# Three products of zeros in each step of a Mamba scan, behind the dt projection

## The chip, the cores and the metric

The kernel runs on one Trainium2 chip with 8 NeuronCores. All cores run the same program on four images each and don't talk to each other. The time is that of one execution in microseconds on the device, from the slowest core. The engines of a core are called PE (TensorE, the matmuls; PEld is its weight load), DVE (VectorE), ACT (ScalarE), POOL (GpSimd) and SP (SyncE, which issues the DMAs here). Each runs its own list of instructions in order and waits on semaphores. PE's clock has two levels, 1.2 and 2.4 GHz, and the profile shows which was granted: 0.50 or 1.00.

## The reference

A tower of four layer pairs (attention and feed-forward in different forms) on 32 images of 96 x 96, in float32, 36 tokens of 192 channels per image. The part that matters is the last attention-like layer, a stack of 16 Mamba layers:

```
def mamba_layer(x, p):
    h = rmsnorm(x, nw)
    u, z = split(einsum('blh,ch->blc', h, in_w))          # 192 -> 2 x 384
    u = silu(causal_conv(u, cw, cb))                      # 4 taps
    dt_r, Bm, Cm = split(einsum('bli,ci->blc', u, xp_w))  # 48 + 16 + 16
    dt = softplus(einsum('blr,ir->bli', dt_r, dtw) + dtb)
    A = -exp(a_log)
    # per token: h = exp(dt * A) * h + dt * u * B ;  y = sum over 16 states of h * C
    y = selective_scan(u, dt, A, Bm, Cm, dp)              # + u * D
    return x + einsum('bli,hi->blh', y * silu(z), ow)
```

## The kernel before, in words

The four images of a core are 144 tokens. In the Mamba stage they are cut into two groups of 72 tokens, so the 16 layers make 32 steps. The 384 inner channels are three chunks of 128 partitions, side by side in 216 columns. The 16 states are eight units of two states.

For each unit, DVE multiplies dt * u by the B rows into PSUM (`drive`, L1749) and runs the scan along the tokens (`scan`, L1771). POOL multiplies the result by the C rows (`read_pool`, L1758). PE adds the two states into the y bank by a product with the identity, 128 x 216 in float32 (`sum_y`, L1792). PE also spreads the rows of B and C over 128 partitions (`fill`, L1679), which ACT copies for POOL (`copy_rows`, L1692). ACT makes the decays exp(dt * A).

The order on each engine is written out by hand, one list a step, and the steps overlap: while the scans of step s run, the projections of step s + 1 are made. On PE a step ends with the products for the next one: the low projection (L1568), B and C (L1595) and dt (L1587). After them stand the first fill of the next step, which waits for DVE's split of the B and C rows into bfloat16 parts (`m_parts`, L1615), and the y sums of units 5, 6 and 7 with the fills between them. The second kind of fill waits for ACT's copy out of its bank. When all y sums of a step are made, DVE multiplies them by silu(z) (`gate`, L1804). Then PE makes the skip product of the next step (L1784, into the y bank, so behind the gate), the out products (L1815), the mean of squares (L1413) and the u products of the next step (L1460). DVE adds the out products to x (`add_out`, L1823) and scales the u products (L1491); the taps of the convolution follow.

A float32 product stands in the trace as two matrix records with two weight loads. The y bank (`Y_BANK`, PSUM bank 4) is used in its first 216 columns (`:JW`). `skip_y` opens the sum there with start=True and every `sum_y` adds.

Of the kernel before, what the change touches and what calls it, by code (L numbers as in the profile page):

```python
# [87 lines left out]
def build(nc, a, out):  # L88
# [8 lines left out]
    def sb(stack, name, shape, dt=F32):  # L97
        return stack.enter_context(nc.sbuf_tensor(name, shape, dt))

    with ctx:  # L100
# [3 lines left out]
        ident = sb(ctx, "ident", [128, 128])  # L104
# [3 lines left out]
        ps = ctx.enter_context(nc.psum_tensor("ps", [128, 8, 512], F32))  # L108
# [1191 lines left out]
        def l3_mamba():  # L1300

            W = T // GROUPS
            JW = JC * W
# [7 lines left out]
            CONV_BANK, DT_BANK, ROW_RING, Y_BANK, DRIVE_RING, OUT_BANK = 0, 1, (2, 3), 4, (5, 6), 7  # L1311
# [4 lines left out]
            with ExitStack() as st:  # L1316
# [8 lines left out]
                u = sb(st, "m_u", [128, 2, JC, W])  # L1325
                zs = sb(st, "m_zs", [128, 2, JC, W])
                low = sb(st, "m_low", [DR + 1, W])
                first = sb(st, "m_first", [3 * BCR, W], BF16)
                rest = sb(st, "m_rest", [3 * BCR, W])
                second = sb(st, "m_second", [3 * BCR, W], BF16)  # L1330
# [11 lines left out]
                hid = sb(st, "m_hid", [128, 2, ST, JC, W])  # L1342

                weights = [S(f"m_weights_{i}") for i in range(SLOTS)]
                names = ("cleared", "norm_got", "pick_got", "picked", "a_exped", "a_set", "squared", "ms_made", "logged", "rstd_made", "normed",
                         "folded", "rstd_placed", "u_made", "u_scaled", "tapped", "u_clipped", "u_steps", "u_exped", "u_ready", "z_made", "z_clipped", "z_steps", "z_exped", "z_ready", "low_made", "low_copied", "bc_made",
                         "split1", "split2", "split3", "split4", "dt_made", "sized", "d_exped", "halved", "seried", "logged_dt", "softened",
                         "stepped", "dtu_made", "filled", "rows_copied", "driven", "pool_read",
# [1 line left out]
                sem = {n: S("m_" + n).sem for n in names}  # L1350
# [7 lines left out]
                def there(s):  # L1358
                    return 0 <= s < STEPS
# [55 lines left out]

                def mean_of():
                    return ps[:, OUT_BANK, KC * W:(KC + 1) * W]

                def z_of():
                    return ps[:, OUT_BANK, (KC + 1) * W:(KC + 1) * W + JW]  # L1420
# [161 lines left out]
                def dt_proj(pe, s):  # L1582
                    if not there(s):
                        return
                    pe.wait_ge(sem["low_copied"], s + 1)
                    for j in range(JC):
                        last = pe.matmul(chunk(DT_BANK, j), w_dt[:, slot(s), j * 128:(j + 1) * 128], low[:, :], start=True, stop=True)  # L1587
                    last.then_inc(sem["dt_made"], 1)
# [251 lines left out]
                with nc.Block() as block:  # L1840
                    @block.sync
                    def _(sp):
                        for layer in range(SLOTS, LAYERS):
                            sp.wait_ge(sem["added"], GROUPS * (layer - SLOTS + 1))
                            load_layer(sp, layer)


                    @block.gpsimd
                    def _(pool):
                        starts = decay[:, :, :, :, :].rearrange("p s n j (b t) -> p (s n j b) t", t=N)[:, :, 0:1]  # L1850
                        pool.memset(starts, 0.0)
                        pool.memset(low[:, :], 1.0).then_inc(sem["cleared"], 1)
                        for s in range(-3, STEPS):
                            read_pool(pool, s + 2, 3)
                            read_pool(pool, s + 2, 4)
                            exponents(pool, s + 2, 6)
                            exponents(pool, s + 2, 7)
                            read_pool(pool, s + 2, 5)
                            read_pool(pool, s + 2, 6)
                            read_pool(pool, s + 2, 7)  # L1860
                            exponents(pool, s + 3, 4)
                            read_pool(pool, s + 3, 0)
                            read_pool(pool, s + 3, 1)
                            exponents(pool, s + 3, 5)
                            read_pool(pool, s + 3, 2)

                    @block.tensor
                    def _(pe):
                        for s in range(-1, STEPS + 1):
                            fill(pe, s, 1)  # L1870
                            sum_y(pe, s - 1, 6)
                            fill(pe, s, 2)
                            sum_y(pe, s - 1, 7)
                            skip_y(pe, s)
                            out_proj(pe, s - 1)
                            fill(pe, s, 3)
                            sum_y(pe, s, 0)
                            mean(pe, s + 1)
                            fill(pe, s, 4)
                            u_proj(pe, s + 1)  # L1880
                            sum_y(pe, s, 1)
                            z_proj(pe, s + 1)
                            sum_y(pe, s, 2)
                            sum_y(pe, s, 3)
                            fill(pe, s, 5)
                            sum_y(pe, s, 4)
                            low_proj(pe, s + 1)
                            bc_proj(pe, s + 1)
                            dt_proj(pe, s + 1)
                            fill(pe, s + 1, 0)  # L1890
                            sum_y(pe, s, 5)

                    @block.scalar
                    def _(act):
                        act.preload_act_table_set(LOG_EXP_TABLES)
                        fold_norm(act, 0)
                        set_a(act, 0)
                        for s in range(0, STEPS + 1):
                            copy_rows(act, s - 1, 0)
                            decays(act, s - 1, 2)  # L1900
                            decays(act, s - 1, 3)
                            decays(act, s - 1, 4)
                            decays(act, s - 1, 5)
                            decays(act, s - 1, 6)
                            unit_decays(act, s - 1, 4)
                            decays(act, s - 1, 7)
                            square(act, s)
                            copy_rows(act, s - 1, 1)
                            root(act, s)
                            unit_decays(act, s - 1, 5)  # L1910
                            fold_norm_next(act, s)
                            exp_u(act, s)
                            unit_decays(act, s - 1, 6)
                            set_a_next(act, s)
                            copy_low(act, s)
                            unit_decays(act, s - 1, 7)
                            copy_rows(act, s - 1, 2)
                            exp_dt(act, s)
                            exp_z(act, s)
                            decays(act, s, 0)  # L1920
                            decays(act, s, 1)

                    @block.vector
                    def _(dve):
                        for s in range(-1, STEPS + 1):
                            add_out(dve, s - 1)
                            drive(dve, s, 4)
                            scan(dve, s, 3)
                            scan(dve, s, 4)
                            drive(dve, s, 5)  # L1930
                            scale_u(dve, s + 1)
                            scale_x(dve, s + 1)
                            taps(dve, s + 1)
                            clip_u(dve, s + 1)
                            drive(dve, s, 6)
                            scan(dve, s, 5)
                            silu_u(dve, s + 1)
                            drive(dve, s, 7)
                            scan(dve, s, 6)
                            split(dve, s + 1)  # L1940
                            clip_z(dve, s + 1)
                            series_dt(dve, s + 1)
                            soften(dve, s + 1)
                            scan(dve, s, 7)
                            dt_u(dve, s + 1)
                            silu_z(dve, s + 1)
                            drive(dve, s + 1, 0)
                            drive(dve, s + 1, 1)
                            scan(dve, s + 1, 0)
                            drive(dve, s + 1, 2)  # L1950
                            gate(dve, s)
                            scan(dve, s + 1, 1)
                            scan(dve, s + 1, 2)
                            drive(dve, s + 1, 3)
# [211 lines left out]
```

## Time and profile before

| | us |
|---|---|
| median of 3 runs (976.87 to 980.93) | 979.54 |
| profiled execution | 984.49 |
| its span, slowest core (core 1) | 982.7 |
| spans of the other cores | 966.8 to 974.3 |
| PE busy in the span | 789.2 |
| DVE busy in the span | 718.2 |
| ACT busy in the span | 551.9 |
| POOL busy in the span | 402.6 |

The profile is of one execution, on the slowest core. A busy PE isn't PE at its peak, since its products are pipelined and their ends are modelled. "Idle before" is the time in which an engine stood still ahead of a group of instructions, with what released it. The granted clock (PEclk) is a share of 2.4 GHz. The Mamba stage fills the span from about 280 us to 945 us.

### The profile page before, as it was taken

Reading aid. Unit: us, or ns where it says so; the run is one execution under the profiler, and the core shown is the slowest. Engines: PE = TensorE matmul, PEld = TensorE weight load, DVE = VectorE, ACT = ScalarE, POOL = GpSimd, SP = SyncE. Lnnn points to the kernel's source line nnn. Section 1 sums busy time; section 2 is a strip of 40 time slices with the busy share of each in tenths; the row PEclk is TensorE's granted clock in tenths of the full one; section 3 lists DMA queues with packets and bytes.
Section 4 is the critical chain, followed back from the end, with each engine's and each line's share of the span. In section 5 each row is a group of like instructions: output and inputs, shape, how many; then the busy total and the mean of one; then the engine's idle time right before and its main releaser. Section 6 shows DMA issues by size and latency. Waiting matters only on the chain. (4 is left out here: it accounts for less than half of the span.)

```text
span 982.7 us, 16999 instructions; the slowest of 8 cores (966.8 to 982.7 us)
## 1 busy us (share of the span) xinstructions
PE 789.2 (80%) x5386; PEld 684.0 (70%) x5386; DVE 718.2 (73%) x1709; ACT 551.9 (56%) x1722; POOL 402.6 (41%) x409
## 2 busy tenths in 40 slices
PE   4865768767668888888888888888887888888866
PEld 3655657656667777777777777768776777777745
DVE  2353324231167899999999999998999989999931
ACT  3132231223455567776677766777667776677621
POOL 1000000010034455556555655565655656555630
PEclk7756857555657788788888888987889878888865
DMA  8203223300000111011110110201112011000010
GB/s 200 68 1 113 67 52 107 102 1 1 1 0 1 26 34 59 1 58 30 31 59 1 59 30 30 59 2 58 27 34 59 1 59 29 31 1 1 1 35 5
DMA packets 17841, 37.67 MB, mean 38 GB/s; under 512 B 4471, under 2 KB 11920, under 8 KB 17528
## 3 DMA queue, kind: packets, MB, share of 16 engines
q1 hardware_dynamic: 17752, 36.59, 13.4%
q8 instruction: 43, 0.70, 0.3%
q14 instruction: 46, 0.38, 0.1%
HBM read 36.47 MB, written 0.11 MB: 37 GB/s over the span
## 5 line engine op out<-in xcount | busy, mean ns | idle before, releaser
L1758 POOL TENSOR_TENSOR m_hid<-m_hid,m_rows 128x432 f32<-128x432 f32 x256 | 279.8, 1098 | 268.2 <-DVE m_hid L1771 216.4
L1792 PE MATMUL ps<-m_hid,ident 128*128 128x216 f32 x1024 | 307.6, 441 | 1.8 <-POOL m_hid L1758 1.7
L1771 DVE TENSOR_TENSOR_SCAN m_hid<-m_decay,ps 128x432 f32<-128x432 f32 x256 | 261.2, 1041 | 0.8 <-ACT m_decay L1707 0.6
L1792 PEld LDWEIGHTS ps<-m_hid,ident 128*128 128x128 f32 x1024 | 220.3, 239 | 7.0 <-POOL m_hid L1758 2.8
L1707 ACT ACTIVATE m_decay<-m_dt,m_a_neg 128x70 f32<-128x70 f32 x768 | 196.8, 340 | 0.0
L1749 DVE TENSOR_TENSOR ps<-m_dtu,ps 128x432 f32<-128x432 f32 x256 | 150.8, 601 | 1.1
L1720 POOL TENSOR_TENSOR m_exponent<-m_dt,m_a_neg 128x432 f32<-128x432 f32 x128 | 116.4, 919 | 18.4 <-DVE m_dt L1654 18.4
L1679 PE MATMUL ps<-m_parts,m_pick 96*128 96x72 bf16 x1024 | 81.2, 225 | 43.4 <-DVE m_parts L1615 35.3
L1679 PEld LDWEIGHTS ps<-m_parts,m_pick 96*128 96x128 bf16 x1024 | 68.5, 118 | 66.2 <-DVE m_parts L1615 39.7
L1526 ACT ACTIVATE m_eu<-m_eu 128x216 f32<-128x216 f32 x32 | 12.3, 383 | 108.5 <-DVE m_eu L1517 108.5
L1732 ACT ACTIVATE m_decay<-m_exponent 128x420 f32<-128x420 f32 x128 | 69.0, 539 | 4.1 <-POOL m_exponent L1720 4.0
L267 POOL MEMSET at_v<- 72x408 f32 x3 | 1.3, 434 | 150.2 <-POOLq L126 150.2
L1460 PEld LDWEIGHTS ps<-m_hn,m_w_in 96*128 96x128 f32 x384 | 49.3, 204 | 15.1 <-issue 15.0
L1506 DVE SCALAR_TENSOR_TENSOR ps<-m_us,m_w_mid,ps 128x70 f32<-128x70 f32 (+2 forms) x288 | 59.0, 282 | 0.0
L1460 PE MATMUL ps<-m_hn,m_w_in 96*128 96x72 f32 x384 | 52.5, 290 | 6.0 <-DVE m_hn L1439 6.0
L1784 PEld LDWEIGHTS ps<-m_u,m_diag_d 128*128 128x128 f32 x192 | 27.6, 217 | 38.6 <-issue 38.6
L1460 PE MATMUL ps<-xn,m_w_in 96*128 96x72 f32 x384 | 52.9, 291 | 0.0
L1784 PE MATMUL ps<-m_u,m_diag_d 128*128 128x72 f32 x192 | 31.7, 308 | 23.8 <-DVE m_yz L1804 23.8
L1460 PEld LDWEIGHTS ps<-xn,m_w_in 96*128 96x128 f32 x384 | 49.1, 205 | 0.0
L1692 ACT ACTIVATE m_rows<-ps 128x432 f32<-128x432 f32 (+1 forms) x96 | 45.1, 469 | 1.8 <-PE ps L1679 1.8
L1815 PE MATMUL ps<-m_yz,m_w_scan 128*96 128x72 f32 x384 | 44.5, 274 | 0.5 <-DVE m_yz L1804 0.5
L1815 PEld LDWEIGHTS ps<-m_yz,m_w_scan 128*96 128x96 f32 x384 | 41.7, 190 | 1.1 <-DVE m_yz L1804 1.1
(279 smaller groups left out, 1171.8 us busy)
## 6 DMA issues: line engine op xcount, KB each, us to landing
m_w_in<-in_m_w_in SPq DMA_DIRECT2D x16, 576.0 KB
m_w_scan<-in_m_w_scan SPq DMA_DIRECT2D x16, 313.5 KB
m_w_mid<-in_m_w_mid SPq DMA_DIRECT2D x16, 223.5 KB
m_diag_d<-in_m_diag_d SPq DMA_DIRECT2D x16, 192.0 KB
moe_w<-in_moe_w SPq DMA_DIRECT2D x2, 1344.0 KB, 10.7
f_w<-in_f_w SPq DMA_DIRECT2D x4, 576.0 KB, 7.3
m_w_dt<-in_m_w_dt SPq DMA_DIRECT2D x16, 73.5 KB
f_w<-in_f_w SPq DMA_DIRECT2D x2, 384.0 KB
```

The costliest lines, as they stand in the source:

```text
L1460: last = pe.matmul(place, w_in[:, slot(s), k, first_col:first_col + 128], source[:, k, :], start=k == 0, stop=k == KC - 1)
L1506: dve.scalar_tensor_tensor(o, images(us[:, j, :])[:, :, :N - back], conv_w(s, j, 3 - back), o, ALU.mult, ALU.add).then_inc(sem["tapped"], 1)
L1679: last = pe.matmul(ps[:, row_bank(s, f), at * W:(at + 1) * W], pick[:, place, :], parts[:, s % 2, :], start=True, stop=True)
L1707: last = act.activation(images(decay[:, s % 2, n, j, :])[:, :, 1:], images(dt[:, s % 2, j, :])[:, :, 1:], ACT.Exp, scale=a_neg[:, slot(s), ...
L1720: engine.tensor_tensor(exponent_of(unit), every_state(dt[:, s % 2, :, :]), scales, ALU.mult).then_inc(sem["exponents_made"], 1)
L1732: act.activation(unit_of(decay, s, unit).rearrange(every_image, t=N)[:, :, 1:], exponent_of(unit).rearrange(every_image, t=N)[:, :, 1:], A ...
L1749: dve.tensor_tensor(driven(unit).rearrange("p (n j t) -> p n j t", n=STATES_PER_UNIT, j=JC), every_state(dtu[:, s % 2, :, :]), row_of_dve( ...
L1758: pool.tensor_tensor(mine, mine, spread(rows[:, s % 2, unit, :]), ALU.mult).then_inc(sem["pool_read"], 1)
L1771: dve.tensor_tensor_scan(unit_of(hid, s, unit).rearrange("p n j t -> p (n j t)"), unit_of(decay, s, unit).rearrange("p n j t -> p (n j t)" ...
L1784: pe.matmul(chunk(Y_BANK, j), diag_d[:, slot(s), j, :], u_of(s)[:, j, :], start=j == 0, stop=False, skip_group_check=True)
L1792: last = pe.matmul(ps[:, Y_BANK, :JW], ident[:, :], hid[:, s % 2, n, :, :].rearrange("p j t -> p (j t)"), start=False, stop=unit == SUM_OR ...
L1815: last = pe.matmul(ps[:CP, OUT_BANK, m * W:(m + 1) * W], w_scan[:, slot(s), j, ST + 1 + m * CP:ST + 1 + (m + 1) * CP], yz[:, j, :], start= ...
```

## The change

A tile of zeros, `m_still`, 128 x 216, is filled once by POOL at the head of the stage, and PE waits for it once. In each step PE issues three products of the identity with this tile behind the dt projection, into columns 216 to 432 of the y bank, which nothing reads. They neither open nor close a sum (start=False, stop=False), wait for nothing and signal nothing. `warm`'s last argument is not used.

```
+                still = sb(st, "m_still", [128, JW])
...
-                names = ("cleared", "norm_got", ...
+                names = ("cleared", "stilled", "norm_got", ...
...
+                def warm(pe, s, f):
+                    if not there(s):
+                        return
+                    pe.matmul(ps[:, Y_BANK, JW:2 * JW], ident[:, :], still[:, :], start=False, stop=False, skip_group_check=True)
...
                     def _(pool):
                         starts = decay[:, :, :, :, :].rearrange("p s n j (b t) -> p (s n j b) t", t=N)[:, :, 0:1]
+                        pool.memset(still[:, :], 0.0).then_inc(sem["stilled"], 1)
                         pool.memset(starts, 0.0)
...
                     def _(pe):
+                        pe.wait_ge(sem["stilled"], 1)
                         for s in range(-1, STEPS + 1):
...
                             dt_proj(pe, s + 1)
+                            warm(pe, s, 0)
+                            warm(pe, s, 1)
+                            warm(pe, s, 2)
                             fill(pe, s + 1, 0)
                             sum_y(pe, s, 5)
```

## Rows read from the trace of the kernel before

**Rows 1.** The page: span, busy shares by engine, granted clock in 40 slices.
```profile
span 982.7 us, 16999 instructions; the slowest of 8 cores (966.8 to 982.7 us)
...
PE 789.2 (80%) x5386; PEld 684.0 (70%) x5386; DVE 718.2 (73%) x1709; ACT 551.9 (56%) x1722; POOL 402.6 (41%) x409
...
PEclk7756857555657788788888888987889878888865
```

**Rows 2.** Groups by line, DVE, 310.2 to 944.2: busy, mean ns, idle before, releaser.
```profile
L1804 DVE TENSOR_TENSOR m_yz<-m_zs,ps 128x216 f32<-128x216 f32 x32 | 12.1, 377 | 13.3 <-PE ps L1792 13.2
...
L1491 DVE TENSOR_TENSOR m_us<-ps,m_rs 128x216 f32<-128x216 f32 x30 | 11.1, 371 | 4.2 <-PE ps L1460 4.2
...
L1823 DVE TENSOR_TENSOR xn<-xn,ps 96x144 f32<-96x144 f32 x31 | 9.1, 292 | 6.8 <-PE ps L1815 6.8
```

**Rows 3.** Stretches from gate to gate: length; busy PE, PEld, DVE, ACT, POOL; clock.
```profile
310.20:944.20 634.00, 548.55 (x3904) 474.49 (x3904) 599.45 (x1336) 443.37 (x1452) 377.17 (x371) 0.84 0.10 30
583.07:603.49 20.42, 17.94 (x128) 15.42 (x128) 19.62 (x45) 15.68 (x51) 12.21 (x13) 0.83 0.23 70
...
623.26:643.04 19.78, 16.70 (x128) 14.37 (x128) 19.54 (x45) 15.69 (x51) 12.22 (x13) 0.91 0.25 72
...
663.06:685.47 22.41, 20.09 (x128) 17.81 (x128) 19.84 (x45) 16.09 (x53) 12.61 (x13) 0.73 0.21 63
```

**Rows 4.** The same view, cut where the clock changes and at a gate.
```profile
597.07:603.89 6.82, 6.04 (x30) 4.86 (x30) 6.16 (x14) 6.72 (x27) 3.07 (x3) 0.50 0.00 0
...
638.02:641.44 3.42, 3.42 (x19) 2.76 (x19) 3.35 (x9) 3.36 (x13) 1.37 (x2) 0.50 0.00 0
641.44:658.50 17.06, 13.99 (x121) 12.24 (x119) 16.82 (x40) 10.94 (x38) 10.85 (x11) 1.00 0.00 1
658.50:663.06 4.56, 4.06 (x21) 2.82 (x18) 4.37 (x9) 4.56 (x18) 2.63 (x3) 0.50 0.01 4
663.06:668.75 5.69, 5.17 (x28) 5.13 (x29) 4.48 (x7) 3.27 (x12) 3.47 (x4) 0.50 0.07 10
```

**Rows 5.** Timeline of PE, 634.3 to 644.3: start, length, line, tiles, records, idle before.
```profile
635.59 0.89 PE L1587 MATMUL ps<-m_low,m_w_dt 49*128 49x72 f32 x6
637.60 0.37 PE L1679 MATMUL ps<-m_parts,m_pick 96*128 96x72 bf16 x6 [1.13 <-DVE m_parts L1615]
...
639.56 1.79 PE L1792 MATMUL ps<-m_hid,ident 128*128 128x216 f32 x4
641.14 0.50 PE L1679 MATMUL ps<-m_parts,m_pick 96*128 96x72 bf16 x6
641.48 0.97 PE L1792 MATMUL ps<-m_hid,ident 128*128 128x216 f32 x4
643.56 0.86 PE L1784 MATMUL ps<-m_u,m_diag_d 128*128 128x72 f32 x6 [1.11 <-DVE m_yz L1804]
```

**Rows 6.** Groups by line, POOL, 200 to 330.
```profile
L1852 POOL MEMSET m_low<- 49x72 f32 x1 | 0.2, 207 | 0.0
```

**Rows 7.** Timeline of all engines from the gate at 603.49.
```profile
603.49 0.38 DVE L1804 TENSOR_TENSOR m_yz<-m_zs,ps 128x216 f32<-128x216 f32 x1 [0.56 <-PE ps L1792]
...
609.32 0.37 DVE L1491 TENSOR_TENSOR m_us<-ps,m_rs 128x216 f32<-128x216 f32 x1
...
611.41 1.67 PE L1792 MATMUL ps<-m_hid,ident 128*128 128x216 f32 x8
```

**Rows 8.** Timeline of DVE and ACT ahead of the gate at 643.04.
```profile
640.41 1.12 DVE L1749 TENSOR_TENSOR ps<-m_dtu,ps 128x432 f32<-128x432 f32 x2
640.48 0.51 ACT L1692 ACTIVATE m_rows<-ps 128x432 f32<-128x432 f32 x1
```

**Rows 9.** Timeline of DVE from the gate at 663.06.
```profile
663.06 0.38 DVE L1804 TENSOR_TENSOR m_yz<-m_zs,ps 128x216 f32<-128x216 f32 x1 [0.15 <-PE ps L1792]
...
667.07 0.30 DVE L1823 TENSOR_TENSOR xn<-xn,ps 96x144 f32<-96x144 f32 x1 [1.21 <-PE ps L1815]
...
670.87 0.38 DVE L1491 TENSOR_TENSOR m_us<-ps,m_rs 128x216 f32<-128x216 f32 x1 [0.57 <-PE ps L1460]
```

More of the change, by code:

```diff
@@ L1327, in l3_mamba @@
                 low = sb(st, "m_low", [DR + 1, W])
+                still = sb(st, "m_still", [128, JW])
                 first = sb(st, "m_first", [3 * BCR, W], BF16)
@@ L1344, in l3_mamba @@
                 weights = [S(f"m_weights_{i}") for i in range(SLOTS)]
-                names = ("cleared", "norm_got", "pick_got", "picked", "a_exped", "a_set", "squared", "ms_made", "logged", "rstd_made", "normed",
+                names = ("cleared", "stilled", "norm_got", "pick_got", "picked", "a_exped", "a_set", "squared", "ms_made", "logged", "rstd_made", "normed",
                          "folded", "rstd_placed", "u_made", "u_scaled", "tapped", "u_clipped", "u_steps", "u_exped", "u_ready", "z_made", "z_clipped", "z_steps", "z_exped", "z_ready", "low_made", "low_copied", "bc_made",
@@ L1417, in mean_of, with warm @@
                     return ps[:, OUT_BANK, KC * W:(KC + 1) * W]
+                def warm(pe, s, f):
+                    if not there(s):
+                        return
+                    pe.matmul(ps[:, Y_BANK, JW:2 * JW], ident[:, :], still[:, :], start=False, stop=False, skip_group_check=True)
                 def z_of():
@@ L1850, in _ @@
                         starts = decay[:, :, :, :, :].rearrange("p s n j (b t) -> p (s n j b) t", t=N)[:, :, 0:1]
+                        pool.memset(still[:, :], 0.0).then_inc(sem["stilled"], 1)
                         pool.memset(starts, 0.0)
@@ L1868, in _ @@
                     def _(pe):
+                        pe.wait_ge(sem["stilled"], 1)
                         for s in range(-1, STEPS + 1):
@@ L1889, in _ @@
                             dt_proj(pe, s + 1)
+                            warm(pe, s, 0)
+                            warm(pe, s, 1)
+                            warm(pe, s, 2)
                             fill(pe, s + 1, 0)
```

## The prediction

> **What bounds the kernel now.** I read the page's busy shares and its line of the granted TensorE clock first [rows 1]. Over the whole span PE has the larger share (80%, against 73% for DVE), but the share alone misleads: in the right-hand two thirds of the line the clock reads 8 or 9 tenths, so PE there runs part of the time at its lower level. Next come the groups by line inside the Mamba stage, from the first gate product to the last [rows 2]: of the 634 us, DVE waits 13.3 us ahead of the gate (L1804), 4.2 ahead of L1491 and 6.8 ahead of L1823, each time for a PE result. Its other lines there hardly wait. So DVE sets the pace, and PE sets it only where it is late.
>
> The next view is the busy time from gate to gate [rows 3]. There are 32 gates (one a step), 31 intervals, 634.0 / 31 = 20.45 us a step. One step took 20.42 us at a mean granted clock of 0.83, one 19.78 us at 0.91, one 22.41 us at 0.73. In the 19.78 us step DVE was busy for 19.54: that is the floor which DVE sets. In the 22.41 us step it was busy for 19.84 only. What makes steps longer than the floor is thus the clock, not more work. The last view is the same table cut where the clock changes [rows 4]: the clock stands at 0.50 (1.2 GHz) in stretches of 3.42 us and 6.82 us, and once for longer, of which 5.69 us lie behind a gate; between them it is at 1.00 (2.4 GHz).
>
> **Where the low stretch comes from.** In the timeline of PE through the end of the 19.78 us step [rows 5], the dt projection is issued at 635.59 and over at 636.48; PE then has nothing for 1.13 us, until the split B and C rows (m_parts) let the first fill start at 637.60. The clock falls at 638.02 [rows 4]. PE then does the fills and the y sums of units 5 and 6 at the lower level (1.79 us for a unit's four matrix records, against 0.97 at the higher one), and the clock is back at 641.44, before the gate's sum is done.
>
> **The change, part by part.** (1) One memset of 128 x 216 on POOL at the start of the stage, and one wait of PE for it. The nearest row is the 0.2 us memset of m_low, 49 x 72 [rows 6]. PE's first work in the stage waits for a layer norm's result, and POOL is idle then. I take nothing; bounds 0 to 0.5 us, once.
>
> (2) Three products of zeros a step, 128 x 216 with the identity as weights: the same form as the y sums. Eight such records at the higher level took 1.67 us [rows 7], four took 0.97 [rows 5]: 0.175 for each further one. Three products are six records: 0.97 + 2 x 0.175 = 1.32 us. They start on the heels of the dt projection and the gap is 1.13 us, so the first fill starts 0 to 0.2 us later. That fill is wanted by the drive of the next step's unit 0, which started at 640.41 [rows 8], 2.8 us behind the fill's start: hidden. The dt projection signals by itself, so ACT's size step isn't held up. At the lower level the six would take up to 6 / 4 x 1.79 = 2.69 us, and the fill would be 1.6 us late: still hidden from that drive, but not from the y sums behind it. The direct cost at the higher level is 0; bounds 0 to 0.2 us a step.
>
> (3) What it does to the clock is the whole question, since it has no direct price. The gap behind the dt projection closes, so I expect the clock not to fall at 638.0. Then the fills and sums of units 5 and 6, which took from 637.60 to 641.35, run at 2.4 GHz: two fills at about 0.37 and two sums at 0.97, less overlap, some 2.1 us, so they end near 639.8. But the next fill can't follow. It needs a bank that ACT empties with its copy of the rows, 640.48 to 640.99 [rows 8], and started at 641.14 [rows 5]; this copy is held by ACT's order, not by PE. So PE now stands idle from 639.8 to 641.1, works for 1.3 us (third fill, sum of unit 7, done at 642.45), and is idle again for 1.11 us until the gate releases the skip product at 643.56 [rows 5]. That is 2.4 us of idle in 3.8, an emptier place than the one that was filled (1.13 us, with busy stretches on both sides). I take it that the clock falls there instead, in most steps, at about the gate, and is low from then on.
>
> The Trainium skill's page "TensorE: Matmul & The Clock Gate", section "A second HAM failure mode: psum-queue depth-cycling", says that short idle times between groups of matmuls, if they come often, are enough to make the clock oscillate. The trace agrees: it falls with no gap over 1.3 us near it. It speaks against this change: filling one gap of three leaves the oscillation.
>
> The price of a low stretch behind the gate is in the 22.41 us step [rows 9]. The gate starts at 663.06, the clock is low for 5.69 us more [rows 4]; add_out (L1823) waits 1.21 us for the out products, and L1491 starts at 670.87, 7.81 us behind the gate. At the higher level it came 609.32 - 603.49 = 5.83 us behind it [rows 7]. The loss is 1.98 us for 5.69 us of low clock. Ahead of the gate DVE has work to hide a slow PE; behind it the skip, out, mean and u products stand in one chain to L1491.
>
> The two lengths seen most, 3.42 and 6.82 us, then cost 3.42 / 5.69 x 1.98 = 1.19 us and 6.82 / 5.69 x 1.98 = 2.37 us. I give each half of the steps: 1.78. One step in ten I leave without a fall: 1.60. The step becomes 19.78 + 1.60 = 21.38 us; before it was 20.45. The difference is 0.93 us, times 31 = 28.9 us; with the direct bounds of up to 0.2 us a step (some of it hidden) I say 29.5.
>
> The profiled execution took 984.49 us (its span is 982.7), 4.95 above the median of the three runs, 979.54. It goes to 1014.0, and the median to 979.5 + 29.5 = **1009 us**. If all stretches were short, 1.19 x 0.9 = 1.07, so 20.85 a step and +12 us: 992. If all were long, 2.37, so 22.15 and +53: 1032. That is the forecast's own range.
>
> **The rivals.** A: the clock stays up for the whole step, or falls where DVE has cover. Then every step is at DVE's floor: (20.45 - 19.78) x 31 = 20.8 us less, 959 us. For it: DVE's 13.3 us ahead of the gate [rows 2] come from sums at the lower level. Against it: the two idle times around the last sum remain, and nothing is put into them.
>
> B: nothing changes. Either zeros don't count as work for the clock, so it falls where it did, and the products lie in the gap at no cost; or the new mixture of steps comes to the same mean, as the old one did from 19.78 to 22.41. That is 980 us. The same page, section "Part 1: The HAM clock gate", tells in a warning on HAM traces that zero operands don't trip another throttle, the peak-current limiter, as that depends on the data; if the granted clock followed the data likewise, the products would be free and useless, the sum 980. No row here has zeros on PE, so nothing here bears on it. Against the rest of B: for the same mean the low stretches behind the gate would have to cost 0.67 us a step, under even the short one's 1.19.
>
> C: the low stretch lasts through the z products too, as the longest one did (from before 663.06 to 668.75, behind a start ahead of the gate [rows 4]). A whole 10 us behind the gate would cost 10 / 5.69 x 1.98 = 3.5 us, 23.3 a step, +88. In a third to half of the steps, mixed with the forecast's, it gives +49 to +59: about 1034. It decides from the point where PE, at 1.2 GHz, no longer has enough packed work to get its clock back.
>
> **How the numbers follow.** Forecast 0.67, A 0.12, B 0.13, C 0.08. A measurement of this kernel can tell 0.5% (4.9 us) from no change. Faster is A, 0.12; within 0.5% is B, 0.13; slower is the forecast and C, 0.75. The range runs from 970, below B, to 1035: it leaves out A and half of C, 0.16. The forecast alone: 992 to 1032.
>
> **What would show it.** In the profile of the changed kernel: six more records of L1792's form behind the dt projection, with the first fill at most 0.2 us later against m_parts; the clock at 1.00 through the sums of units 5 and 6; the wait ahead of the gate (13.3 us) gone; the clock falling between the last y sum and the out products; and the waits of DVE ahead of L1491 and L1823 (now 4.2 and 6.8 us) grown to some 40 us or more together. If the clock still falls ahead of the first fill, B holds. If those waits stay small and the gate's is gone, A does, and the forecast fails at the step that puts the fall at the gate.

## The result

The changed kernel takes 1027.39 us (median of 4 runs, 1024.52 to 1033.56) against 978.89 us before: 1.0504 times as long, 95% interval 1.0451 to 1.0557. The profiled execution took 1024.52 us, its slowest core is core 6.

The groups of DVE in the Mamba stage of the changed kernel, from the first gate to the last (busy, mean ns, idle before, releaser), answer to [rows 2]; the lines have moved by 6. The fourth line is one that hardly waited before.

```profile
L1810 DVE TENSOR_TENSOR m_yz<-m_zs,ps 128x216 f32<-128x216 f32 x32 | 11.9, 372 | 2.5 <-PE ps L1798 2.5
...
L1497 DVE TENSOR_TENSOR m_us<-ps,m_rs 128x216 f32<-128x216 f32 x30 | 11.3, 376 | 26.8 <-PE ps L1466 26.8
...
L1829 DVE TENSOR_TENSOR xn<-xn,ps 96x144 f32<-96x144 f32 x31 | 9.1, 295 | 13.7 <-PE ps L1821 13.7
...
L1613 DVE CAST m_first<-ps 96x72 bf16<-96x72 f32 x30 | 6.4, 212 | 33.1 <-PE ps L1601 33.1
```

The same line of the kernel before, in the same view:

```profile
L1607 DVE CAST m_first<-ps 96x72 bf16<-96x72 f32 x30 | 6.1, 203 | 2.7 <-PE ps L1595 2.7
```

The wait ahead of the gate fell from 13.3 to 2.5 us. The waits behind it rose: L1497 (the scaling of the u products) from 4.2 to 26.8, L1829 (add_out) from 6.8 to 13.7, L1613 (the first part of the split of B and C) from 2.7 to 33.1. That is -10.8 + 22.6 + 6.9 + 30.4 = +49.1 us; the stage itself went from 634.0 us (core 1) to 685.5 us (core 6), so these four lines hold nearly all of it.

Stretches from gate to gate on core 6 (length; busy PE, PEld, DVE, ACT, POOL; granted clock; DMA), for [rows 3]:

```profile
300.40:985.90 685.50, 590.81 (x4090) 526.25 (x4090) 601.63 (x1336) 443.38 (x1452) 377.16 (x371) 0.85 0.10 28
638.37:664.91 26.54, 23.94 (x134) 21.71 (x134) 19.88 (x45) 15.67 (x51) 12.20 (x13) 0.68 0.18 54
664.91:684.69 19.78, 16.39 (x134) 14.22 (x134) 19.54 (x45) 13.65 (x47) 12.21 (x13) 1.00 0.01 1
704.47:727.02 22.55, 19.14 (x134) 17.05 (x134) 20.03 (x45) 13.73 (x47) 12.19 (x13) 0.85 0.00 1
727.02:747.94 20.92, 17.68 (x134) 15.81 (x134) 19.73 (x45) 15.68 (x51) 12.22 (x13) 0.92 0.24 69
814.32:839.30 24.98, 22.38 (x134) 20.23 (x134) 19.78 (x46) 15.67 (x51) 12.20 (x13) 0.73 0.20 58
```

Most steps are now either at full clock throughout and at DVE's floor (19.78 us, clock 1.00), or far longer (26.54 us, clock 0.68); a few lie between. The mean clock over the stage is 0.85 against 0.84 before: the kernel has lost 5% at a slightly higher clock. Counted over the eight cores, from gate to gate without the first and last interval of each:

| low stretch in the step | steps before | steps after | step after, us |
|---|---|---|---|
| none | 0 | 122 | 19.77 to 20.03 |
| 3.4 us | 74 | 22 | 20.91 to 21.27 |
| 6.8 us | 124 | 12 | 22.14 to 22.56 |
| 10.2 us | 33 | 0 | |
| 13.7 us | 0 | 17 | 24.97 to 24.99 |
| 17.1 us | 0 | 59 | 26.38 to 26.59 |

(One step before had two low stretches.) What differs is where they lie. Before, all but one, the first of that step's two, began from 13.7 us behind one gate on, ahead of the next. After, all begin between 0.33 us ahead of a gate and 2.6 us behind it. And in the changed kernel the length goes with the place: all that began 0.33 us ahead of a gate up to the gate lasted 6.8 us, 0.10 to 1.06 us behind it 17.1 us, from there to 1.38 us behind it 3.4 us, and 2.50 to 2.63 us behind it 13.7 us. The mean step is (122 x 19.8 + 22 x 21.0 + 12 x 22.4 + 17 x 25.0 + 59 x 26.5) / 232 = 22.1 us against 20.5, counted the same way.

A step at full clock, timeline of PE on core 6, for [rows 5]:

```profile
677.24 0.89 PE L1593 MATMUL ps<-m_low,m_w_dt 49*128 49x72 f32 x6
678.06 1.36 PE L1423 MATMUL ps<-m_still,ident 128*128 128x216 f32 x6
679.26 0.37 PE L1685 MATMUL ps<-m_parts,m_pick 96*128 96x72 bf16 x6
679.46 0.97 PE L1798 MATMUL ps<-m_hid,ident 128*128 128x216 f32 x4
680.27 0.36 PE L1685 MATMUL ps<-m_parts,m_pick 96*128 96x72 bf16 x6
680.47 0.97 PE L1798 MATMUL ps<-m_hid,ident 128*128 128x216 f32 x4
682.78 0.35 PE L1685 MATMUL ps<-m_parts,m_pick 96*128 96x72 bf16 x6 [1.34 <-ACT m_rows L1698]
```

The six records of the products (L1423) close the gap behind the dt projection, and the sums of units 5 and 6 run at 0.97 us. Behind them PE stands idle for 1.34 us for ACT's copy of the rows.

The step of 26.54 us, cut where its clock changes:

```profile
638.37:639.40 1.03, 0.52 (x5) 0.55 (x5) 1.03 (x3) 1.03 (x6) 0.68 (x1) 1.00 0.00 0
639.40:656.46 17.06, 17.06 (x81) 15.94 (x80) 11.72 (x28) 7.28 (x21) 8.04 (x8) 0.50 0.28 84
656.46:664.91 8.45, 6.37 (x54) 5.23 (x52) 7.13 (x15) 7.36 (x26) 3.48 (x4) 1.00 0.00 0
```

And the places in it where PE or DVE waited, with the u products between. The timeline of PE:

```profile
638.88 1.06 PE L1790 MATMUL ps<-m_u,m_diag_d 128*128 128x72 f32 x6 [1.26 <-DVE m_yz L1810]
...
644.63 2.81 PE L1466 MATMUL ps<-xn,m_w_in 96*128 96x72 f32 x12
```

and of DVE in the same step:

```profile
641.90 0.30 DVE L1829 TENSOR_TENSOR xn<-xn,ps 96x144 f32<-96x144 f32 x1 [0.75 <-PE ps L1821]
647.48 0.38 DVE L1497 TENSOR_TENSOR m_us<-ps,m_rs 128x216 f32<-128x216 f32 x1 [2.34 <-PE ps L1466]
657.57 0.23 DVE L1613 CAST m_first<-ps 96x72 bf16<-96x72 f32 x1 [3.33 <-PE ps L1601]
```

The clock falls 1.03 us behind the gate, half a microsecond after the skip product ends PE's wait, and stays low for 17.06 us, in which the profile has PE busy throughout. DVE waits three times, 6.4 us together. The idle times of PE alone don't tell which steps fall: ahead of the third fill and of the skip product they are 1.33 to 1.35 and 1.25 to 1.27 us in the 110 steps with a low stretch and in the 122 without one.

### The profile page after: what moved, and what is told of

Read it like the earlier page. It is cut to its first block and busy times, and to the rows that moved or that the text cites. A ratio compares the mean times of both kernels' runs of the same rounds, so it can differ in the third digit from the quotient of the medians.

```text
span 1022.7 us, 17385 instructions; the slowest of 8 cores (1006.1 to 1022.7 us)
## 1 busy us (share of the span) xinstructions
PE 821.1 (80%) x5578; PEld 725.3 (71%) x5578; DVE 720.4 (70%) x1709; ACT 550.6 (54%) x1722; POOL 402.8 (39%) x410
## 5 line engine op out<-in xcount | busy, mean ns | idle before, releaser
L1798 PE MATMUL ps<-m_hid,ident 128*128 128x216 f32 x1024 | 286.4, 417 | 0.8 <-POOL m_hid L1764 0.7
L1798 PEld LDWEIGHTS ps<-m_hid,ident 128*128 128x128 f32 x1024 | 208.5, 226 | 5.4 <-POOL m_hid L1764 1.8
L1685 PEld LDWEIGHTS ps<-m_parts,m_pick 96*128 96x128 bf16 x1024 | 61.3, 109 | 68.4 <-issue 57.5
L1685 PE MATMUL ps<-m_parts,m_pick 96*128 96x72 bf16 x1024 | 72.4, 209 | 45.5 <-ACT m_rows L1698 45.4
L1466 PEld LDWEIGHTS ps<-m_hn,m_w_in 96*128 96x128 f32 x384 | 63.2, 249 | 10.3 <-issue 9.8
L1466 PE MATMUL ps<-m_hn,m_w_in 96*128 96x72 f32 x384 | 64.0, 333 | 3.8 <-DVE m_hn L1445 3.7
L1466 PE MATMUL ps<-xn,m_w_in 96*128 96x72 f32 x384 | 65.7, 337 | 0.0
L1466 PEld LDWEIGHTS ps<-xn,m_w_in 96*128 96x128 f32 x384 | 61.7, 249 | 0.0
L1821 PE MATMUL ps<-m_yz,m_w_scan 128*96 128x72 f32 x384 | 51.8, 303 | 0.5 <-DVE m_yz L1810 0.5
L1821 PEld LDWEIGHTS ps<-m_yz,m_w_scan 128*96 128x96 f32 x384 | 48.9, 217 | 0.8 <-DVE m_yz L1810 0.8
```

The costliest lines, as they stand in the source:

```text
L1466: last = pe.matmul(place, w_in[:, slot(s), k, first_col:first_col + 128], source[:, k, :], start=k == 0, stop=k == KC - 1)
L1685: last = pe.matmul(ps[:, row_bank(s, f), at * W:(at + 1) * W], pick[:, place, :], parts[:, s % 2, :], start=True, stop=True)
L1798: last = pe.matmul(ps[:, Y_BANK, :JW], ident[:, :], hid[:, s % 2, n, :, :].rearrange("p j t -> p (j t)"), start=False, stop=unit == SUM_OR ...
L1821: last = pe.matmul(ps[:CP, OUT_BANK, m * W:(m + 1) * W], w_scan[:, slot(s), j, ST + 1 + m * CP:ST + 1 + (m + 1) * CP], yz[:, j, :], start= ...
```

## The experiments

Each run takes the changed kernel and alters the fillers as said; times are compared with the kernel before. Two theories at first. The clock: the products move the fall of the clock from a place that DVE covers to one where a chain of PE work is waited for. Occupancy: the products cost their own time on PE.

**Both places filled.** Two more products of zeros ahead of the skip product, written to the dt bank, whose contents are dead by then (the y bank is read by the gate at that time):

```
+ pe.matmul(ps[:, DT_BANK, :JW], ident[:, :], still[:, :], start=False, stop=False, skip_group_check=True)  # hold
...
  sum_y(pe, s - 1, 7)
+ hold(pe, s - 1)
+ hold(pe, s - 1)
  skip_y(pe, s)
```

> The three products behind the dt projection stay; two more products of zeros stand ahead of the skip product (into the dt bank, whose contents are dead there), in the 1.11 us in which PE waits for the gate. Theory (the clock): in the changed kernel the clock falls just behind the gate, since PE is nearly idle there, and stays low for 13.7 to 17 us; with that place filled too it falls nowhere in a step, all steps take the floor of 19.78 us, and the time is 979 - 31 x 0.67 = 958 us (950 to 966). Rival (occupancy: the products cost their own time on PE): five products instead of three, 1027 us or more.

Measured: 955.64 us, 0.9771 times the kernel before (0.9749 to 0.9794). The stage on the slowest core, in the view by stretches:

```profile
308.30:915.00 606.70, 523.36 (x4211) 456.09 (x4212) 596.65 (x1335) 443.39 (x1452) 377.22 (x371) 1.00 0.11 32
```

The timeline of PE at a gate:

```profile
425.42 0.97 PE L1803 MATMUL ps<-m_hid,ident 128*128 128x216 f32 x4
426.23 0.89 PE L1428 MATMUL ps<-m_still,ident 128*128 128x216 f32 x4
427.66 0.86 PE L1795 MATMUL ps<-m_u,m_diag_d 128*128 128x72 f32 x6 [0.53 <-DVE m_yz L1815]
```

The granted clock is 1.00 over the whole stage, on every core without a low stretch, and the gaps between gates are 19.77 to 20.02 us. Five products instead of three made the kernel 72 us faster. Occupancy is out, and this version beats both kernels. PE still stands idle for 0.53 us at the gate, where it was 1.26, and for 1.34 us ahead of the third fill.

**The gate alone.** As above without the three products behind the dt projection.

> Only the two products ahead of the skip product, none behind the dt projection. Theory (the clock): the gap behind the dt projection is open again, so the clock falls ahead of the gate as in the kernel before, where DVE covers most of it; the long steps of 22.4 us, whose low stretch reaches behind the gate, may go: 962 to 980 us. Rival (occupancy): two products at a third of the 48 us each, about 1010 us.

Measured: 971.72 us, 0.9944 (0.9926 to 0.9963). The clock falls ahead of the gate as before (of 232 steps 31 have no low stretch, in the rest it begins 13.6 to 16.3 us behind the last gate). The steps of 22 us are gone; the longest is 21.1. So this place alone is a gain, of 0.4 to 0.7%, small since the other fall is mostly covered: with that one filled too, as in the run above, the kernel is another 16 us faster, 0.5 us a step.

**One product.** `warm` once instead of three times.

> One product behind the dt projection instead of three. Theory (the clock): it fills less than half of the 1.13 us, so it depends on whether the clock still falls there; between the kernel before and the changed one, 978 to 1010 us, and in the trace every step either has its low stretch ahead of the gate or behind it. Rival (occupancy): a third of the loss, 979 + 16 = 995 us, the same in every step.

Measured: 1021.09 us, 1.0415 (1.0353 to 1.0477): above the clock theory's range by 11, and much above occupancy's third. One product already does nearly what three do: 50 of 232 steps have a low stretch of 17.1 us begun 0.1 to 1.1 us behind the gate, 107 have none. One product brings most of the loss of three, so the loss is no price per product.

**Narrow products.** Eight columns instead of 216:

```
- pe.matmul(ps[:, Y_BANK, JW:2 * JW], ident[:, :], still[:, :], ...)
+ pe.matmul(ps[:, Y_BANK, JW:JW + 8], ident[:, :], still[:, :8], ...)
```

> Three products behind the dt projection, each of 8 columns instead of 216: the same instructions, weight loads and places, hardly any work. Theory (the clock): they do not keep PE busy, the clock falls where it fell before, 979 us (974 to 984). Rival (the instructions themselves: their issue and weight loads delay the fill and the sums): 1027 us, as the changed kernel.

Measured: 978.58 us, 0.9989 (0.9964 to 1.0013): no change. Timeline of PE in a step of it:

```profile
488.54 0.89 PE L1593 MATMUL ps<-m_low,m_w_dt 49*128 49x72 f32 x6
489.36 0.88 PE L1423 MATMUL ps<-m_still,ident 128*128 128x8 f32 x6
490.56 0.54 PE L1685 MATMUL ps<-m_parts,m_pick 96*128 96x72 bf16 x6 [0.33 <-DVE m_parts L1621]
490.91 1.79 PE L1798 MATMUL ps<-m_hid,ident 128*128 128x216 f32 x4
```

Six narrow records and their weight loads cost nothing at this place, and they don't hold the clock, although the idle time shown has shrunk from 1.13 to 0.33 us: the sum behind runs at 1.79 us.

**Ones instead of zeros.** `pool.memset(still[:, :], 1.0)`.

> The changed kernel with the tile filled with ones instead of zeros. Theory (the clock follows what PE does, not the data): as the changed kernel, 1027 us (1010 to 1035). Rival (zeros count for less): with ones the low stretches or their places differ, and the time leaves that range.

Measured: 1032.06 us, 1.0525 (1.046 to 1.059), against 1.0504 with zeros; 61 steps of 17.1 us against 59, 121 without a low stretch against 122. Zeros and ones make no difference here; no other data was tried.

**One and two.** One product behind the dt projection, two ahead of the skip product.

> One product behind the dt projection and two ahead of the skip product. One alone gave 1021 us, with the low stretches behind the gate, so one is enough to keep the clock up at the dt projection. Theory: both places filled, no low stretch, 956 us as with three and two. Rival (one was just short in some steps): some steps keep a low stretch ahead of the gate, 960 to 972 us.

Measured: 958.84 us, 0.9802 (0.9785 to 0.982): between the two guesses. 76 of 232 steps keep a low stretch, each begun 13.9 to 15.0 us behind the last gate, at 20.0 us a step or less for 41 of them and 20.43 for 35. One product is a little short.

**Eight and two.** Eight behind the dt projection, two ahead of the skip product.

> Eight products behind the dt projection and two ahead of the skip product: ten further records of 0.175 to 0.18 us, 1.8 us of PE a step more than with three and two. Theory (no direct cost while the clock is up: the first fill is 1.8 us later, and the drive that wants it came 2.8 us behind its start): 956 us, at most 960. Rival (each product costs its own time): 31 x 1.8 = 56 us more, 1012 us; a quarter of it, if DVE covers most, 970.

Measured: 957.62 us, 0.9799 (0.9759 to 0.984). Timeline of PE and DVE:

```profile
481.62 3.19 PE L1423 MATMUL ps<-m_still,ident 128*128 128x216 f32 x16
482.48 0.29 DVE L1626 SCALAR_TENSOR_TENSOR m_parts<-m_second,m_rest_of,m_rest 96x72 bf16<-96x72 bf16 x1
484.65 0.36 PE L1690 MATMUL ps<-m_parts,m_pick 96*128 96x72 bf16 x6
485.64 1.12 DVE L1760 TENSOR_TENSOR ps<-m_dtu,ps 128x432 f32<-128x432 f32 x2
```

The fill starts 1.9 us after its parts are ready (482.77), still 1 us ahead of the drive that wants it. While the clock is up even eight products have no price that shows: the mean step is 19.84 us, against 19.80 with three and two.

**Between the sums.** The changed kernel with two products behind the sum of unit 6, in the 1.34 us idle for ACT's copy; 0.61 us of it remained.

> The changed kernel with two more products behind the y sum of unit 6, in the idle time ahead of the third fill (1.3 us), none ahead of the skip product. Theory A (the idle time at the gate, 1.1 to 1.3 us, with the short products behind it, is by itself what lets the clock fall): little gained, 1000 to 1030 us. Theory B (it takes both idle times together): the falls become rare, 958 to 985 us.

Measured: 1012.54 us, 1.0366 (1.0327 to 1.0406): its theory A, which expected little gain. Of the two idle times that the sums of units 5 and 6 leave, the one at the gate decides most; filling only part of the other gave back 15 of the 48 us.

**More products behind the gate.** What remained was why a low stretch behind the gate lasts 17 us. Four more products behind the u products, and in another kernel two behind the fill that follows the out products:

```
  u_proj(pe, s + 1)          # first kernel
+ warm(pe, s, 0)             # four times
...
  fill(pe, s, 3)             # second kernel
+ warm(pe, s, 0)             # twice
```

> The changed kernel with four more products of zeros right behind the u products, where the long low stretches (17.1 us in 59 of 232 steps) run. Theory (a low stretch behind the gate lasts because PE has mostly short products there, and long products of the identity bring the clock back, as the y sums did ahead of the gate in the kernel before): most stretches end by 6.8 us or 10.2 us and none lasts 17.1, though each step has eight more records of 0.18 to 0.36 us behind the u products; the time is 1000 to 1025 us, as the added work costs in part what it gives. Rival (the stretch ends only when the DVE-bound part of the step comes, whatever PE runs): stretches of 13.7 to 17.1 us stay in a quarter of the steps and the time rises above 1030 us.

> The changed kernel with two more products right behind the out products and the fill after them, earlier in the chain. Theory: the low stretches get shorter, 3.4 to 6.8 us, and the long ones go; but the four records stand in the chain to the u products and cost up to 4 x 0.36 us where the clock is low: 1005 to 1030 us. Rival: long stretches stay and the four records add their time, above 1035 us.

Measured: 1078.96 us, 1.1036 (1.1015 to 1.1057), and 1009.03 us, 1.0299 (1.0261 to 1.0337). One step of the first, from gate to gate, in the view by stretches:

```profile
521.16:547.49 26.33, 23.73 (x142) 21.90 (x142) 19.88 (x45) 15.68 (x51) 12.21 (x13) 0.74 0.18 55
```

and one of the second:

```profile
498.26:521.38 23.12, 19.89 (x138) 17.90 (x138) 19.73 (x46) 15.67 (x51) 12.21 (x13) 0.85 0.21 62
```

Behind the u products the theory failed. No stretch lasts 17.1 us, as it said, but 113 of 232 steps have one of 13.7, the added work makes each as long as before, and the time is above 1030 us, as the rival said. Behind the out products the theory held: every low stretch is 3.4 (34 steps) or 6.8 us (94), none longer, and although PE does more work in the chain the kernel is 18 us faster than the changed one. Stretches that began 0.10 to 1.06 us behind the gate, which lasted 17.1 us in the changed kernel, lasted 6.8 us here; those from 2.5 us on lasted 3.4 instead of 13.7. That the low stretch simply waits for a later part of the step, whatever PE runs, is thus out: the work that stands early in it counts. What exactly the clock follows there stays open, also why it falls in one step and not in the next with the same idle times.

## Why the prediction was right or wrong

- Direct cost of the products, 0 to 0.2 us a step: right, and nearer 0. The fill starts at 679.26, 0.06 us after its parts (made from 678.91 to 679.20), as before. With eight products it is still nothing.
- The gap closes and the clock stays up through the sums of units 5 and 6: right. These take 0.97 us each, and the wait ahead of the gate went from 13.3 to 2.5 us.
- The idle time moves to the gate: right. 1.34 us ahead of the third fill (1.3 was expected), 1.26 us ahead of the skip product, and every low stretch begins at the gate. The section "A second HAM failure mode: psum-queue depth-cycling" of the Trainium skill's page "TensorE: Matmul & The Clock Gate" says that short idle times of PE between groups of matmuls, if frequent enough, make the clock oscillate. The trace agrees: with one gap filled the clock still falls in 110 of 232 steps, and no gap of PE in the stage is over 1.35 us.
- The price of a low stretch behind the gate, 1.19 us for 3.42 and 2.37 us for 6.82: right. Such steps should have been 20.97 and 22.15 us, and were 20.91 to 21.27 and 22.14 to 22.56.
- How many and how long: wrong, and this is the term that was mis-sized. I had nine steps in ten with a low stretch of 3.4 or 6.8 us at 1.78 us in the mean, 21.38 us a step and +29.5 us. It was 110 steps of 232, less than half, at 4.9 us in the mean, since 76 of them lasted 13.7 or 17.1 us and cost 5.2 to 6.8 us each; 22.1 us a step and +48.5. Half as many falls and 2.8 times the price of each: the two errors partly cancel, and that the sum came as near as it did is in part luck.
- Where the lengths came from: from stretches of the kernel before that began ahead of the gate, with the y sums of units 5 to 7 in them. At the gate PE comes into the low stretch with skip, out and u products; the two kernels with added products behind the gate show that the work there changes the length. The trace before had a stretch of the right kind, which I overlooked. The low stretch in the first step of core 1 and the whole of that step, in the view by stretches:

```profile
310.39:327.45 17.06, 16.77 (x78) 16.23 (x79) 12.52 (x29) 6.06 (x20) 8.48 (x9) 0.50 0.00 1
310.20:336.60 26.40, 22.68 (x128) 20.83 (x128) 19.87 (x46) 13.64 (x47) 12.18 (x13) 0.68 0.00 1
```

It begins 0.19 us behind the gate, lasts 17.06 us, and DVE waits 1.22, 2.35 and 2.73 us in that step, at the three places at which it waits in the changed kernel: 26.40 us without any of the products. (The table of low stretches leaves each core's first interval out.) The 2.7 us that L1607 waited in the whole stage are this one step's. Stretches of 10.2 us were no single case either: four on this core.
- Rival C (stretches of 10 us and more behind the gate, in a third to half of the steps, +49 to +59 us) names what happened in a third of the steps, and its time is nearer than the forecast's. Its stretches were still too cheap, 3.5 us against 5.2 to 6.8, and it had short ones in most of the other steps, where 122 steps of 232 had none. Its 0.08 was too little: I gave the short ones everything.
- Rival A's mechanism, a clock that stays up at 19.78 us a step, is real, but needs the second place: 955.64 us with it, where A said 959. Rival B falls with the place of the stretches and with the ones: the products do hold the clock, and zeros do as well as ones. The warning on HAM traces in "Part 1: The HAM clock gate" of the Trainium skill's page "TensorE: Matmul & The Clock Gate" says that all-zero operands don't trip another throttle, the peak-current limiter; the traces here show levels 0.50 and 1.00 only, so no run shows that one.
- The sign to look for, L1491 and L1823 at 40 us or more together: 40.5. The third wait, 33.1 us for the B and C products, I had not named; a stretch of 6.8 us would not have reached them.
- Two readings were loose, without effect on the sum: the clock's line in [rows 1] also has sevens in its right-hand part and ends in a 6 and a 5, and eight falls before had a gap of PE of up to 1.37 us within 6 us ahead of them.

## What to carry to other kernels

Filler work on PE had no price of its own here while another engine covered it (eight products a step), but it moved the fall of the clock to the next thin place of the loop, where PE has little to do. Find out first what stands behind that place: a fall ahead of work that another engine covers cost 0.5 to 0.7 us a step here, one in front of a chain that is waited for 1.1 to 6.8. Filling only the place that DVE covered lost 5%, only the one at the gate gained 0.6%, both gained 2.3%. Judge by the waits of the bounding engine, not by the mean clock. And look at the odd steps of a trace, the first ones too: one of them had the price.

## What the runs showed of the hardware that I had not expected

The clock stayed at 0.50 for 17.06 us in which the profile has PE busy for 17.06 us: busy time in the profile does not tell when the clock comes back. Three narrow products that filled most of the idle time in the profile (0.33 us left of 1.13) did not hold it, while two wide ones that left 0.53 of 1.26 us at the gate did. And the same mean clock (0.84 and 0.85 over the stage) went with 634.0 and 685.5 us of the stage.
